# A residual kept one column aside for half of its rows, with the engines' orders placed anew

## The diff under test

X and Y keep their rows 64 to 127 one column further on, so that a shifted tile is one piece of 128 rows at the same columns: one copy, one subtraction and one centring product take the place of two each. Whatever writes X or Y, and the closing transpose of X, now goes by halves of the rows instead. `normalise` writes its result back to PSUM, and `add_bias` reads it there. The lists of all engines are in another order; the four closing transposes stand at the end of theirs.

```diff
+def last_units(i, lag):
+    return [i - lag] if UNITS - NT <= i - lag < UNITS else []
...
         def shifted(src, b, t):
+            return src[:, b, TILE * t:TILE * t + TILE]
+
+        def halves(b, first, width):
             for lo in (0, 64):
-                off = TILE * t + 1 - lo // 64
-                yield slice(lo, lo + 64), src[lo:lo + 64, b, off:off + TILE]
+                off = first + lo // 64
+                yield slice(lo, lo + 64), slice(off, off + width)
...
             def centred_rows(u):
-                wait(pe, W.y_done, u + 1)
-                for half, (rows, src) in enumerate(shifted(Y, b, t)):
-                    wait(pe, W.xc_half, 2 * u + half)
-                    ins = mm(p_f[:, 128:256], centre[rows, :], src, start=(half == 0), stop=(half == 1))
-                    ins.then_inc(W.xc_half, 1)
+                wait(pe, W.y_done, 2 * u + 2)
+                wait(pe, W.fn_ready, u)
+                mm(p_f[:, 128:256], centre[:], shifted(Y, b, t), start=True, stop=True).then_inc(W.xc_done, 1)
...
             def finish(w):                                            # TensorE
-                transpose(p_q[:, 128 * k:128 * k + 128], X[:, b, 1 + TILE * t:1 + TILE * t + TILE], ident[:]
-                          ).then_inc(W.fin_tr, 1)
+                for half, (rows, cols) in enumerate(halves(b, TILE * t, TILE)):
+                    wait(pe, W.fin_tr, 2 * k + half)
+                    first = 128 * k + 64 * half
+                    transpose(p_q[:, first:first + 64], X[rows, b, cols], ident[rows, rows]).then_inc(W.fin_tr, 1)
...
             def split_rows(u):                                        # VectorE
-                wait(dve, W.xs_hi_ready, 2 * u + 2)
-                for rows, src in shifted(X, b, t):
-                    v.tensor_tensor(xs_lo[rows, u % NT, :], src, xs_hi[rows, u % NT, :].bitcast(F32), ALU.subtract
-                                    ).then_inc(W.xs_lo_ready, 1)
+                wait(dve, W.xs_hi_ready, u + 1)
+                v.tensor_tensor(xs_lo[:, u % NT, :], shifted(X, b, t), xs_hi[:, u % NT, :].bitcast(F32), ALU.subtract
+                                ).then_inc(W.xs_lo_ready, 1)
...
             def add_attention(u):
-                v.tensor_tensor(Y[:, b, cols], p_f[:, 0:TILE], X[:, b, cols], ALU.add).then_inc(W.y_done, 1)
+                for rows, cols in halves(b, TILE * t, TILE):
+                    v.tensor_tensor(Y[rows, b, cols], p_f[rows, 0:TILE], X[rows, b, cols], ALU.add
+                                    ).then_inc(W.y_done, 1)
...
             def normalise(u):
-                for c in range(len(FCH)):
-                    wait(dve, w1_done[c], u)
-                v.scalar_tensor_tensor(f_n[:], p_f[:, 128:256], vecs[:, layer, V_G:V_G + 1], f_r[:],
-                                       ALU.mult, ALU.mult).then_inc(W.fn_mul, 1)
+                v.scalar_tensor_tensor(p_f[:, 128:256], p_f[:, 128:256], vecs[:, layer, V_G:V_G + 1], f_r[:],
+                                       ALU.mult, ALU.mult).then_inc(W.fn_mul, 1)
...
             def add_bias(u):
-                v.tensor_scalar(f_n[:], f_n[:], vecs[:, layer, V_B:V_B + 1], None, ALU.add).then_inc(W.fn_ready, 1)
+                for c in range(len(FCH)):
+                    wait(dve, w1_done[c], u)
+                v.tensor_scalar(f_n[:], p_f[:, 128:256], vecs[:, layer, V_B:V_B + 1], None, ALU.add
+                                ).then_inc(W.fn_ready, 1)
...
             def add_ffn(u):
-                v.scalar_tensor_tensor(X[:, b, cols], p_v[:, 0:TILE], vecs[:, layer, V_B2:V_B2 + 1], Y[:, b, cols],
-                                       ALU.add, ALU.add).then_inc(W.x_next, 1)
+                for rows, cols in halves(b, TILE * t, TILE):
+                    v.scalar_tensor_tensor(X[rows, b, cols], p_v[rows, 0:TILE], vecs[rows, layer, V_B2:V_B2 + 1],
+                                           Y[rows, b, cols], ALU.add, ALU.add).then_inc(W.x_next, 1)
...
             def split_rows(u):                                        # ScalarE
-                for rows, src in shifted(X, b, t):
-                    copy(xs_hi[rows, u % NT, :], src).then_inc(W.xs_hi_ready, 1)
+                copy(xs_hi[:, u % NT, :], shifted(X, b, t)).then_inc(W.xs_hi_ready, 1)
```

```diff
-            for i in range(UNITS + 6):
-                for w in out_units(i, 3):
-                    finish(w)
...
+            for i in range(UNITS + 14):
+                for u in at(i, 5):
+                    hidden(u, 0)
+                for u in at(i, 3):
+                    transposes(CPU * u + 1, 1)
+                for u in at(i, 5):
+                    hidden(u, 2)
...
+                for u in at(i, 5):
+                    ffn_out(u)
...
+                for u in last_units(i, 11):
+                    finish(u)
```

More of the change, by code:

```diff
@@ L213, in build @@
             pt_done pt_out v_out pv_done o_out
-            wo_done y_done xc_half fsq_ready var_done rb_done r_copied fn_mul fn_ready
+            wo_done y_done xc_done fsq_ready var_done rb_done r_copied fn_mul fn_ready
             w2_done x_next fin_tr fin_add""".split()
@@ L357, in project_high @@
                     wait(pe, gate_done[0], turns["hidden"])
-                    wait(pe, W.x_next, turns["out"])
+                    wait(pe, W.x_next, 2 * turns["out"])
                     turns["v"] += 1
                 if n == 0:
-                    pe.wait_ge(W.x_first, 1)
-                wait(pe, W.xs_hi_ready, 2 * (u + 1))
+                    pe.wait_ge(W.x_first, 2)
+                wait(pe, W.xs_hi_ready, u + 1)
                 wait(pe, W.w_lo_ready, CHUNKS * layer + c + 1)
@@ L370, in project_low @@
                 u, hh = divmod(n, CPU)
-                wait(pe, W.xs_lo_ready, 2 * (u + 1))
+                wait(pe, W.xs_lo_ready, u + 1)
                 mm((p_q, p_k, p_v)[which][:], xs_lo[:, u % NT, :], w_hi[:, u // NT % 2, chunk_cols(hh * 3 + which)],
@@ L425, in attend @@
                 if n == 0:
-                    pe.wait_ge(W.x_first, B)
+                    pe.wait_ge(W.x_first, 2 * B)
                 wait(pe, W.o_out, n)
@@ L445, in out_projection @@
                     wait(pe, W.wo_load, 16 * (layer + 1))
-                    wait(pe, W.fn_mul, u)
+                    wait(pe, W.fn_ready, u)
                 for k in range(PAIRS):
@@ L509, in finish @@
                 k = w % NT
-                wait(pe, W.x_next, w + 1)
+                wait(pe, W.x_next, 2 * w + 2)
                 if k == 0:
@@ new lines, in _ @@
+            for i in range(UNITS + 14):
[5 more added lines that the diff above has]
+                    hidden(u, 2)
+                for u in at(i, 4):
+                    out_projection(u, 0)
+                for u in at(i, 3):
+                    scores(CPU * u + 1)
+                for u in at(i, 5):
+                    hidden(u, 1)
+                for u in at(i, 2):
+                    project_high(CPU * u + 1, 0)
+                    project_low(CPU * u + 1, 0)
+                for u in at(i, 3):
+                    probs_transposed(CPU * u)
+                for u in at(i, 2):
+                    project_high(CPU * u + 1, 1)
+                for u in at(i, 4):
+                    out_projection(u, 1)
+                for u in at(i, 5):
+                    ffn_out(u)
+                for u in at(i, 2):
+                    project_low(CPU * u + 1, 1)
+                    transposes(CPU * u, 1)
+                for u in at(i, 4):
+                    centred_rows(u)
+                for u in at(i, 3):
+                    attend(CPU * u)
+                for u in at(i, 2):
+                    transposes(CPU * u, 0)
+                for u in at(i, 4):
+                    variance(u)
+                for u in at(i, 2):
+                    project_high(CPU * u, 2)
+                    project_low(CPU * u, 2)
+                for u in at(i, 1):
+                    project_high(CPU * u, 0)
+                    project_high(CPU * u, 1)
+                    project_low(CPU * u, 0)
+                    project_low(CPU * u, 1)
+                for u in at(i, 3):
+                    probs_transposed(CPU * u + 1)
+                for u in at(i, 2):
@@ L521, in _ @@
                     project_high(CPU * u + 1, 2)
                     project_low(CPU * u + 1, 2)
[L523 to L526, removed]
+                    scores(CPU * u)
                 for u in at(i, 1):
-                    scores(CPU * u)
-                for u in at(i, 0):
-                    project_low(CPU * u, 0)
                     if u == 0:
                         first_rows(1)
+                for u in at(i, 4):
+                    root_rows(u)
@@ L533, in _ @@
                 for u in at(i, 3):
-                    root_rows(u)
-                for u in at(i, 0):
-                    project_high(CPU * u, 1)
+                    attend(CPU * u + 1)
                 for u in at(i, 2):
[L538 to L541, removed]
```

(194 more changed lines are left out.)

## What the kernel has to compute

```python
def shift_tokens(t):
    a, s = jnp.split(t, 2, -1)
    s = jnp.pad(s, ((0, 0), (1, 0), (0, 0)))[:, :-1]
    return jnp.concatenate([a, s], -1)

def ffn_layer(x, g, bln, W1, b1, W2, b2):
    mu = x.mean(-1, keepdims=True)
    var = ((x - mu) ** 2).mean(-1, keepdims=True)
    xn = (x - mu) / jnp.sqrt(var + 1e-05) * g + bln
    hg = xn @ W1 + b1
    a, gate = jnp.split(hg, 2, -1)
    return a * jax.nn.gelu(gate, approximate=False) @ W2 + b2

for i in range(DEPTH):                                   # 6
    x = attn_layer(shift_tokens(x), Wqkv[i], ...) + x    # 16 heads of 64, windows of 32, rotary
    x = ffn_layer(shift_tokens(x), ...) + x
```

## Where the time went without the edit

| | |
|---|---|
| time, median of 3 runs | 532.82 us (532.5 to 533.0) |
| time of the profiled execution | 532.64 us |
| span of its slowest core | 530.6 us |
| TensorE busy | 467.4 us (88%) |
| VectorE busy | 460.6 us (87%) |
| ScalarE busy | 405.3 us (76%) |
| GpSimd busy | 328.1 us (62%) |
| chain that ended last | VectorE 38%, TensorE 37%, issue 12%, ScalarE 6%, GpSimd 3% |

### Profiler output for the unedited kernel

The page is one execution under the profiler, slowest core; times in us unless marked ns, Lnnn a source line. Parts: engine busy times, 40 slices in busy tenths (PEclk is TensorE's granted clock), DMA queues, the critical chain, the costliest instruction groups (busy, mean ns, idle before and its releaser), DMA issues.

```text
span 530.6 us, 14664 instructions; the slowest of 8 cores (527.4 to 530.6 us)
## 1 busy us (share of the span) xinstructions
PE 467.4 (88%) x5188; PEld 378.6 (71%) x5188; DVE 460.6 (87%) x1240; ACT 405.3 (76%) x788; POOL 328.1 (62%) x298
## 2 busy tenths in 40 slices
PE   0553788999999999999999999999999999999985
PEld 0231566878878778887877877777787788787873
DVE  0477999899999999999999999999999999999743
ACT  0433666879889878988978988978898797797861
POOL 5133768866766765875866777667687675555500
PEclk9995889999999999999999999999999999999996
DMA  8303110125110044011071001061101221100100
GB/s 222 118 0 120 41 35 8 32 72 175 36 41 17 16 132 147 4 43 31 2 230 51 22 22 31 28 215 41 41 2 32 54 68 32 42 16 17 48 6 10
DMA packets 19891, 30.47 MB, mean 57 GB/s; under 512 B 2286, under 2 KB 12524, under 8 KB 19052
## 3 DMA queue, kind: packets, MB, share of 16 engines
q1 hardware_dynamic: 19676, 27.97, 17.4%
q10 hardware_dynamic: 144, 1.57, 1.1%
HBM read 18.26 MB, written 0.26 MB: 35 GB/s over the span
## 4 chain that ended last, share of the span: by engine, by line
DVE 38%; PE 37%; issue 12%; ACT 6%; POOL 3%; DMA 2%; DVEq 0%; ACTq 0%; POOLq 0%
PE bank L436 6%; DVE xs_lo L667 5%; PE bank L387 5%; PE bank L459 4%; DVE probs L754 4%; PE bank L365 3%; PE bank L372 3%; DVE turned L702 3%; ACT w_hi L883 3%; DVE rotated L690 3%; DVE root_t L594 3%; PE bank L448 2%; DMA x_tok<-in_x 2%; DVE ssq L707 2%; DVE total L760 2%
## 5 line engine op out<-in xcount | busy, mean ns | idle before, releaser
L1117 POOL TENSOR_TENSOR rotated<-rotated,root_y 128x512 f32<-128x512 f32 x96 | 99.4, 1046 | 105.3 <-DVE root_y L603 102.6
L1105 POOL TENSOR_TENSOR rotated<-rotated,turned 128x512 f32<-128x512 f32 x96 | 121.9, 1281 | 39.1 <-DVE turned L702 20.6
L372 PE MATMUL bank<-w_hi,xs_lo 128*128 128x512 f32 x144 | 66.4, 461 | 7.5 <-DVE xs_lo L667 7.5
L365 PE MATMUL bank<-w_lo,xs_hi 128*128 128x512 f32 x144 | 67.3, 468 | 6.1 <-DVE turned L702 4.1
L951 ACT ACTIVATE squares<-bank 128x512 f32<-128x512 f32 x96 | 57.0, 594 | 18.4 <-PE bank L372 17.8
L702 DVE TENSOR_TENSOR turned<-bank,tab 128x512 f32<-128x512 f32 x96 | 65.2, 679 | 3.0 <-ACT squares L951 1.6
L690 DVE TENSOR_TENSOR rotated<-bank,tab 128x512 f32<-128x512 f32 x96 | 65.0, 677 | 0.0
L707 DVE TENSOR_REDUCE ssq<-squares 128x8 f32<-128x512 f32 x96 | 63.0, 677 | 1.1 <-ACT squares L951 0.4
L883 ACT ACTIVATE pt<-bank 64x512 f32<-64x512 f32 x96 | 56.4, 588 | 6.2 <-PE bank L418 3.5
L436 PEld LDWEIGHTS bank<-pt,vring 128*64 128x64 f32 x1536 | 50.9, 137 | 12.6 <-issue 11.8
L406 PEld LDWEIGHTS bank<-k_t,qbd 128*64 128x64 f32 x1536 | 49.4, 139 | 13.3 <-issue 13.3
(11 more groups left out here) (115 smaller groups left out, 930.7 us busy)
## 6 DMA issues: line engine op xcount, KB each, us to landing
vring<-vring SPq DMA_DIRECT2D x48, 192.0 KB, 2.4
raw<-in_wqkv SPq DMA_DIRECT2D x5, 1536.0 KB, 10.4
wo<-in_wo SPq DMA_DIRECT2D x6, 512.0 KB, 5.6
w<-in_w SPq DMA_DIRECT2D x6, 341.0 KB
raw<-in_wqkv ACTq DMA_DIRECT2D x1, 1536.0 KB, 9.7
vring<-vring SPq DMA_DIRECT2D x24, 64.0 KB, 2.2
qks<-in_qks SPq DMA_DIRECT2D x6, 128.0 KB, 2.6
w<-in_w SPq DMA_DIRECT2D x6, 128.0 KB
```

The costliest lines, as they stand in the source:

```text
L365: mm(dst[:], xh, w_lo[:, buf, cols], start=True, stop=False)
L372: mm((p_q, p_k, p_v)[which][:], xs_lo[:, u % NT, :], w_hi[:, u // NT % 2, chunk_cols(hh * 3 + which)], start=False, stop=True).then_inc((W ...
L1105: gp.tensor_tensor(x, x, turned[:, n % 2, s, :], ALU.add).then_inc((W.add_q, W.add_k)[s], 1)
L1117: gp.tensor_tensor(x, x, root_y[:, n % 2, HPC * s:HPC * s + HPC].unsqueeze(2).to_broadcast([128, HPC, DH]), ALU.mult).then_inc((W.norm_q, ...
```

## Measured

The edit saved 2.7% of the run time.

The changed kernel takes 518.41 us (median of 4 runs, 516.13 to 519.69) against 532.71 us before, a ratio of 0.9727 with a 95% interval of 0.9692 to 0.9761: 14.3 us less. The span of the profiled execution's slowest core went from 530.6 to 514.2 us.

A forecast was written before the change was run, and what follows sets the result against it. TensorE and VectorE, both nearly full, were taken to bound the kernel. 532.8 - 11.5 (7 to 17 saved over 24 units) + 3.5 at the end gave about 525 us, range 516 to 534.

The forecast's parts named there:

- The split: VectorE, per unit: two subtractions of 615 ns become one of 0.62 to 1.0 us, saving 0.2 to 0.6 us.
- the prediction's terms for VectorE: VectorE's subtraction, bias addition and row-halved additions taken together: 0.1 to 0.5 us lighter per unit.
- The bias from PSUM: VectorE's bias addition, 927 ns in SBUF, reads PSUM like neighbours taking 343 ns: about 0.58 us less per unit.
- The additions cut by rows: Additions into Y and X, halved by rows: two more at up to 343 ns, 0.5 to 0.7 us per unit.
- The centring: One TensorE product of 322 ns and a wait of about 0.25 us go: 0.5 us saved per unit.
- The orders: Instruction lists of the engines: part of the 0.3 to 0.7 us gain per unit depends on their new sequence.
- The end: Four closing transposes behind the last feed-forward block: three more steps, second transpose and hand-overs add about 3.5 us.
- The other side: New orders leave one full engine waiting some 0.3 us longer per unit: about 537 us; slower given 0.23.

## Afterwards

### Why the prediction held, and where its sum was off

**The main cause.** The kernel got 14.3 us faster because VectorE no longer waits behind GpSimd in the middle of the split, and because the new orders turn that time into time of the kernel. Before, the second of two 64-row subtractions took 1.05 us in 21 of 24 units, ending 0.15 us behind a GpSimd instruction of 1.05 us; one 128-row subtraction takes 0.28 us and is through. With that one instruction cut in two again in the changed kernel, and nothing else, the time was 546.7 us, 28.3 us worse, while the subtraction's busy time rose by 27.6 us, about 21 of them waiting. The new orders are needed to cash it in: with all the new operations in the old orders the kernel took 529.5 us, with the new orders and the old operations 548.5.

**What was luck.** The prediction did not see this wait. It had the direction right because the mean that it took away had the wait in it. By its own terms the best end of its sum was 532.8 - 17 + 3.5 = 519.3 us, and the measured 518.4 lies below that; it fell inside the stated range only because the range was wider than the sum. In the middle of the run the gain was 0.83 us a unit, where 0.3 to 0.7 had been said.

**The split: mis-sized.** The prediction said that one full subtraction would take 0.62 to 1.0 us in place of two at 615 ns, saving 0.2 to 0.6 us a unit. It took 0.33 on average and saved 0.90 (21.7 us over 24 units). The step that failed was to read the mean of 615 ns as the cost of the instruction. It was the mean of halves of 0.28 us and halves of 1.05 us that waited; a timeline of VectorE beside GpSimd would have shown it. At 0.5 us a unit above the middle of the forecast it is more than the whole distance between 525 and 518.4; the centring, which gave less than its share, takes some of it back. Added up as they stand, the prediction's terms for VectorE make it 0.1 to 0.7 us a unit lighter, not the 0.1 to 0.5 that it gives; measured in these terms it was 0.84.

**The bias from PSUM: right in its own row, small in the time.** Reading the normalised rows from PSUM was to save 0.58 us a unit; the addition went from 927 to 351 ns. But with the bias back in SBUF alone the kernel lost only 2.8 us, as another SBUF-to-SBUF instruction nearby then waited less (344 to 253 ns, 48 times).

**The additions cut by rows: right.** Writing X and Y in two halves of 64 rows was charged 0.5 to 0.7 us a unit; measured 0.64 (X 8.5 us and Y 6.9 us more over 24 units). 64 rows take as long as 128: 347 and 343 ns into X, 286 and 284 into Y.

**The centring: right in busy time, too much in the sum.** One centring product in place of two was to save 0.5 us a unit on TensorE; its products became 13.8 us shorter, 0.58 a unit. With two products put back alone the time rose by only 3.5 us, while a scaling on VectorE waited 3.5 us less. The gains of single steps don't add: split, bias and centring put back one at a time cost 28.3, 2.8 and 3.5 us, and all old operations together, in the new orders, 30.1.

**The orders: treated as a side term.** The prediction said that part of the gain depends on them. In fact 11.1 of the 14.3 us do: in the old orders the shorter centring and the later end of X, written in two pieces, exposed a wait of TensorE for X, 21.9 us in all. Moving the products that give the values behind the transposes in TensorE's old list took 4.3 us off the time, and a wait for GpSimd's rows appeared there. What the rest of the new orders does for the last 6.9 us stays open.

**The end: right.** 3.5 us were forecast for the four closing transposes behind everything else; one closing step took 1.19 us, and from the last addition into Y to the end of the span the kernel got 2.9 us longer.

**The other side.** The prediction's way to a slower kernel, new orders that leave an engine waiting 0.3 us longer in each unit, did not come: in the middle of the run TensorE was 98% and VectorE 96% busy.

### What to carry to other kernels

Look at the shortest and longest of a group beside its mean before you price an instruction: a mean well above the shortest can mean that the instruction waits inside its own busy time, and a VectorE instruction from SBUF to SBUF is to be laid beside GpSimd's timeline. When an engine is relieved, follow its list to the next wait that the removed work was hiding, and move something independent there; without that, about four fifths of this gain were lost. An order is fitted to its operations: measure it with them.

### What was not expected of the hardware

The same subtraction takes 0.28 us for 64 or 128 rows if it begins 0.16 us ahead of GpSimd's SBUF instruction; begun 0.14 us behind it, it lasts until 0.15 us after GpSimd's end, 1.05 us beside an instruction of 1.05 and 1.28 beside one of 1.28. For the bias addition from SBUF the recorded starts do not decide: it began 0.02 us ahead of GpSimd's and still ended 0.08 us behind it. GpSimd showed no cost: its addition that began 0.12 us ahead of the subtraction's end took 1.29 us, against 1.28 on average. And reading PSUM made an addition faster than reading SBUF (351 against 695 ns in the same orders), although PSUM is not the quicker place: at the end of the run of the kernel before, where GpSimd has nothing left to do, the SBUF form took 0.29 us.
